# Last routing batch moved between tiles, two more weight buffers, and root groups of four from tile 40

## What was changed

Six places change. On ScalarE the exponentials of the last batch go from tile 4 to tile 6. On TensorE the counting matmuls of that batch go from tile 6 to tile 5. On VectorE routing step 6 goes from slot 16 to slot 12 (a tile has four slots), steps 9 to 16 go two to a slot, and step 27 goes from slot 37 to slot 29. The ring of expert weight buffers grows from 4 to 6, so each copy is issued two tiles further ahead. Row-root groups have four tiles from tile 40 on (before: from 48), and run two steps to a slot (before: only the last such group). The `finish` of those tiles is issued four tiles behind the group's end instead of six, and two to a tile from tile 40.

```diff
@@ -47,10 +47,10 @@
 NG = (NPOS + LOAD - 1) // LOAD
 ZN = 48
 ZS = 8
-WS = 4
+WS = 6
 YR = 24
 FR = 20
-ROOTS = (0, 8, 16, 24, 32, 40, 48, 52, 56, 60, 64, 68, NPOS)
+ROOTS = (0, 8, 16, 24, 32, 40, 44, 48, 52, 56, 60, 64, 68, NPOS)
 NR = len(ROOTS) - 1
 NRING = 4
 XR = 4
@@ -235,7 +235,7 @@
         zs = [e_reg[:, ROW * r:ROW * (r + 1)] for r in range(ZN)]
         hb = [u_reg[:, 8192 + 512 * r:8704 + 512 * r] for r in range(2)]
         hs = [u_reg[:, 9216 + 512 * r:9728 + 512 * r] for r in range(4)]
-        ws = [u_reg[:, 11264 + 512 * r:11776 + 512 * r].rearrange("p (m f) -> p m f", m=2) for r in range(WS)]
+        ws = [u_reg[:, at:at + 512].rearrange("p (m f) -> p m f", m=2) for at in (11264, 11776, 12288, 12800, 7168, 7680)]
         yt = [u_reg[:, 13312 + 128 * r:13440 + 128 * r] for r in range(YR)]
         fb = [u_reg[:, 4608 + 128 * r:4736 + 128 * r] for r in range(FR)]
         fill = o_reg[:, 6400:6400 + FILL * ROW].rearrange("p (j w) -> p j w", w=ROW)
@@ -584,7 +584,7 @@
                     turn(j // LOAD + 1)
                 if j >= 3:
                     down(j - 2)
-                if j == 6:
+                if j == 5:
                     count(NB - 1)
                 if j == 12:
                     spread_queue(NB - 1)
@@ -782,7 +782,7 @@
                             scale_page(m)
                     if j % LOAD == 2 and j // LOAD + 1 < NG:
                         keep_h(j // LOAD + 1)
-                if j == 4:
+                if j == 6:
                     exponentials(NB - 1)
                 for t in range(NPOS):
                     if F_AT[t] == j:
@@ -1305,12 +1305,11 @@
                     scale_logits(NB - 1)
                 elif 5 <= slot_at <= 10:
                     route(NB - 1, slot_at - 5)
-                elif 16 <= slot_at <= 37:
-                    route(NB - 1, slot_at - 10)
-                elif j == 13 and m == 2:
-                    route(NB - 1, 28)
+                elif slot_at >= 12:
+                    for s in LAST_STEPS.get(slot_at, ()):
+                        route(NB - 1, s)
                 for n in range(NR - 1):
-                    rate = 1 if n < NR - 2 else 2
+                    rate = 1 if ROOTS[n] < LATE else 2
                     for step in range(rate * (4 * (j - ROOTS[n + 1]) + m - 3), rate * (4 * (j - ROOTS[n + 1]) + m - 2)):
                         if 0 <= step <= RT_STEPS:
                             row_root(n, step)
@@ -1441,6 +1440,9 @@
 ROOT_STAGES = 12
 SCALE_OPS = 3
 ROOT_OPS = 2 + ROOT_STAGES - 1 + SCALE_OPS
+LAST_STEPS = dict(enumerate(((6,), (7,), (8,), (9, 10), (11, 12), (13, 14), (15, 16), (17,), (18,), (19,), (20,), (21,),
+                             (22,), (23,), (24,), (25,), (26,), (27,)), start=12))
+LAST_STEPS[54] = (28,)
 R_STEPS = (2, 1, 1, 2, 1, 1, 1, 2, 3, 1, 1, 1, 1, 1, 1, 2, 2, 2, 2, 2, 2, 3, 3, 1, 2, 3, 1, 2, 2)
 
 
@@ -1453,11 +1455,13 @@
 D_BANK = [(7, 5)[j % 2] if j < 16 else 5 + j % 3 for j in range(NPOS)]
 D_PREV = [max((i for i in range(j) if D_BANK[i] == D_BANK[j]), default=-1) for j in range(NPOS)]
 RT_STEPS = 12
+LATE = 40
 TURN_AT = 5
 F_AT = []
 for n in range(NR):
     for t in range(ROOTS[n], ROOTS[n + 1]):
-        F_AT.append(max(ROOTS[n + 1] + 6, F_AT[t - 1] + 1 if 0 < t < 48 else F_AT[t - 2] + 1 if t else 0))
+        F_AT.append(max(ROOTS[n + 1] + (6 if ROOTS[n] < LATE else 4),
+                        F_AT[t - 1] + 1 if 0 < t < LATE else F_AT[t - 2] + 1 if t else 0))
 G_AT = 6
 W_AT = 2
```

## The computation

```python
# x: 32 x 256 x 128, all float32; 8 experts, each 128 -> 256 -> 128
x = layernorm(x + ssm_block(x))            # projections, 4-tap convolution, state-space scan, gate
h = layernorm(x) * gamma + beta
shared = silu(h @ sw1.T) @ sw2.T           # every row
probs = softmax(h @ router.T)              # 8 experts
top_prob, top_idx = max(probs), argmax(probs)
routed = top_prob * (silu(h @ ew1[top_idx].T) @ ew2[top_idx].T)
out = layernorm(x + shared + routed)
```

## Baseline

| | before |
|---|---|
| median time, us | 396.27 |
| profiled execution, its own time, us | 394.75 |
| its span in the profile, us | 392.9 |
| TensorE matmul busy | 354.8 us, 90% |
| VectorE busy | 309.2 us, 79% |
| ScalarE busy | 249.7 us, 64% |
| GpSimd busy | 171.3 us, 44% |
| first and last matmul of the expert tiles start | 225.81 us, 371.93 us |
| last output scatter starts | 383.83 us |

### Profiler output for the unedited kernel

The page is one execution under the profiler, slowest core; times in us unless marked ns, Lnnn a source line. Parts: engine busy times, 40 slices in busy tenths (PEclk is TensorE's granted clock), DMA queues, the critical chain, the costliest instruction groups (busy, mean ns, idle before and its releaser), DMA issues. The chain is left out here.

```text
span 392.9 us, 8367 instructions
## 1 busy us (share of the span) xinstructions
PE 354.8 (90%) x2684; PEld 265.0 (67%) x2684; DVE 309.2 (79%) x1062; ACT 249.7 (64%) x504; POOL 171.3 (44%) x197
## 2 busy tenths in 40 slices
PE   8999999999999899969979896989999999999800
PEld 3444444444444377857758795979989999999800
DVE  7989986568877777889989686987777887888840
ACT  5999475545545479675556574547767777778520
POOL 2432342430100000002875785077777777657771
PEclk9999999999999999989998996999999999999965
DMA  5216591295420021211331421224233323321110
GB/s 158 82 21 134 129 149 24 83 258 218 168 84 2 3 81 55 67 41 42 95 104 43 117 64 44 69 58 103 64 98 101 89 79 91 81 57 49 54 54 13
DMA packets 46971, 32.69 MB, mean 83 GB/s; under 512 B 26720, under 2 KB 39776, under 8 KB 46928
## 3 DMA queue, kind: packets, MB, share of 16 engines
q1 hardware_dynamic: 41168, 18.04, 19.7%
q0 software_dynamic: 5184, 13.85, 9.9%
q10 hardware_dynamic: 576, 0.27, 0.2%
HBM read 16.20 MB, written 13.84 MB: 76 GB/s over the span
## 5 line engine op out<-in xcount | busy, mean ns | idle before, releaser
L1416 POOL DMA_INDIRECT sorted_rows<-t_reg,slot x64 | 66.5, 1040 | 76.1 <-DVE o_reg L1137 57.7
L1426 POOL DMA_INDIRECT out<-u_reg,e_reg x71 | 70.2, 989 | 28.1 <-ACT u_reg L773 14.4
L765 ACT ACTIVATE u_reg<-bank 128x512 f32<-128x512 f32 x71 | 42.3, 596 | 40.7 <-PE bank L555 40.3
L390 PE MATMUL bank<-work,late 128*128 128x512 f32 (+3 forms) x112 | 50.2, 590 | 0.0
L555 PE MATMUL bank<-u_reg 128*128 128x128 f32 x284 | 43.7, 277 | 1.3 <-DVE u_reg L1218 1.3
L1365 POOL TENSOR_TENSOR work<-work 128x512 f32<-128x512 f32 x18 | 23.0, 1278 | 49.3 <-DVE work L859 49.2
L566 PE MATMUL bank<-u_reg 128*128 128x128 f32 x284 | 43.8, 277 | 0.0
L552 PE MATMUL bank<-u_reg 128*128 128x128 f32 x284 | 43.8, 277 | 0.0
L569 PE MATMUL bank<-u_reg 128*128 128x128 f32 x284 | 43.8, 277 | 0.0
L494 PE MATMUL bank<-w_ext,work 128*128 128x136 f32 x256 | 41.8, 288 | 0.0
L390 PEld LDWEIGHTS bank<-work,late 128*128 128x128 f32 x112 | 21.2, 190 | 27.0 <-issue 26.0
(11 more groups left out here) (217 smaller groups left out, 719.9 us busy)
## 6 DMA issues: line engine op xcount, KB each, us to landing
work<-xT SPq DMA_DIRECT2D x32, 256.0 KB, 2.9
sorted_rows<-o_reg POOLq DMA_DIRECT2D x6, 792.0 KB, 4.1
e_reg<-sorted_rows SPq DMA_DIRECT2D x71, 66.0 KB
out<-u_reg,e_reg POOLq DMA_INDIRECT x71, 2.2
t_reg<-t_reg SPq DMA_DIRECT2D x8, 128.0 KB, 3.4
work<-ew SPq DMA_DIRECT2D x8, 128.0 KB, 4.0
t_reg<-ew SPq DMA_DIRECT2D x1, 1024.0 KB, 10.2
sorted_rows<-t_reg,slot POOLq DMA_INDIRECT x64, 2.4
```

Source lines behind the costliest of these rows:

```text
L390: mm(tap_columns(at, tap), w_taps[:, tap * P:(tap + 1) * P], seen_columns(xT_sb[k % XR], tap), start=(tap == 3), stop=False)
L765: af(hs[j % 4], bank[2 + j % 3][:, :], ACT.Silu).then_inc(S["d_act"], 1)
L1416: g.indirect_dma_start(sorted_rows, bass.IndirectOffsetOnAxis(ap=slot[:, t:t + 1], axis=0), z_rows[:, t, :], None).then_inc(S[f"scat{b}"], 16)
L1426: g.indirect_dma_start(out, bass.IndirectOffsetOnAxis(ap=zs[j % ZN][:, DM:DM + 1].bitcast(I32), axis=0), yt[j % YR], None).then_inc(S[f"d_ ...
```

## Measured

The kernel needs nearly the same time, 0.49% more.

The changed kernel took 396.75 us (median of 19 runs, 395.38 to 397.80) against 394.50 us for the kernel before (19 runs, 393.68 to 397.38). The ratio is 1.0049, 95% interval 1.0034 to 1.0064: slower by half a per cent, where 0.9% faster was forecast. The profiled execution took 395.87 us, its span is 394.1 us (before: 392.9).

The account below looks back on a forecast made before the run. In the expert tiles TensorE was taken as the bound. Gains of 2.5 us (routing stretch) and 0.8 us (page wait) summed to 3.3 us, with the tail hardly moving: 392.8 us predicted, range 389.5 to 396.0.

Parts of the forecast that it names:

- The early part: Routing of the last batch: 2.5 us net in the routing stretch plus 0.8 us at a page wait, 3.3 us gained.
- The counting matmuls of the last batch: On TensorE: start 3.8 us earlier, still waiting some 3.5 us for VectorE's mask, ready at about 239.4.
- VectorE become the limit in tiles 3 to 8: VectorE, with three or four steps per tile, gives back 1 to 2 us through the result banks.
- the spread of the queue: TensorE's routing stretch, including its 1.8 us wait for the queue's step: 2.5 us net gained.
- the first pages of the last batch: TensorE's 0.83 us page wait at 293.83 goes, as scatters start 3 to 5 us earlier: 0.8 us gained.
- The tail: End of the kernel: hardly moves; tile 64's scatter waited only 0.54 us, its root group already ran two steps to a slot.
- the late `finish`: Rival: ScalarE waits about 1 us per group, eight times; 398 us if half reach TensorE; slower by over 1%: chance 0.05.

Follow-up runs that it names:

- the late part alone: Kernel before with only groups of four from tile 40, two root steps to a slot, finish four tiles behind: 400.37 us, ratio 1.0126.
- the early part alone: Changed kernel with root groups, root rate and finish as before; exponentials, count, routing steps and six weight buffers as changed: 391.80 us, ratio 0.9911.

## Review

### Why the prediction was wrong

The prediction was 392.8 us, down from 396.27: 3.3 us from a faster routing of the last batch and nothing lost in the late tiles. The kernel took 396.75 us against 394.50 before in 19 runs each.

**The main cause of the loss: the outputs of the late tile groups are finished too early on ScalarE.** `finish` writes a tile's normalised rows and needs the reciprocal square roots (the roots) of its whole group from VectorE. The change issues it four tiles behind the group's end instead of six for the groups from tile 40 on, while the roots come hardly sooner. ScalarE then stands before the `finish`, the scaling of the next pages stands behind it in the same program, and TensorE waits for those pages. With that distance back at six and all else as changed, the kernel took 392.03 us against 395.18 for the kernel before; with the late part alone it took 400.37; with the late part left out, 391.80.

**The early part was right in sum, by other terms.** TensorE came 3.34 us earlier to the transposes of tile 50, where 3.3 us were forecast. The counting matmuls of the last batch were to start 3.8 us earlier and started 3.4 us earlier, after a wait of 3.07 us for VectorE's mask (about 3.5 forecast). How the lead grows, from the same matmuls in both traces:

- At tile 7 it is 0.34 us only (244.75 against 245.09): the waits for the weight copy and ScalarE's pages were exchanged for the one for VectorE.
- At the transposes of tile 10 it is 0.88 us (251.00 against 251.88). TensorE waited in neither kernel in between, but its clock was at the full level by tile 7 after, and before only in the course of that tile.
- At `down` in tile 11 it is 0.08 us (254.03 against 254.11). The forecast had VectorE become the limit in tiles 3 to 8 and give back 1 to 2 us through the result banks. That came, in tiles 10 and 11 and with 0.8 us: `down` of tile 8 waits until VectorE has added up tile 6, whose bank it uses, and `down` of tile 9 for tile 7. In tiles 3 to 8 such a wait shows once, with 0.27 us.
- Behind the spread of the queue it is 2.09 us, where I had put 2.5: the wait of 1.8 us for the queue's step is gone.
- Behind the first pages of the last batch it is 3.33 us, where I had put 0.8 us more. The gain of 1.24 us is what the weight loads of these transposes had waited before (0.21 and 1.02 us).

These rows of the kernel after show VectorE giving back its part:

```profile
251.35 0.34 DVE L1260 SCALAR_TENSOR_TENSOR u_reg<-bank,e_reg,u_reg 128x128 f32<-128x128 f32 x1
...
251.84 0.68 PE L566 MATMUL bank<-u_reg 128*128 128x128 f32 x4 [0.23 <-ACT u_reg L765]
...
253.54 0.34 DVE L1260 SCALAR_TENSOR_TENSOR u_reg<-bank,e_reg,u_reg 128x128 f32<-128x128 f32 x1
...
254.03 0.68 PE L566 MATMUL bank<-u_reg 128*128 128x128 f32 x4 [0.17 <-DVE u_reg L1260]
```

L1260 adds up a tile and frees its bank, L566 is `down`. Both weight loads start 0.12 us behind the end of L1260. For the first the profile names ScalarE, because an activation ended at 251.80; but that is tile 10's, and tile 8's had ended at 249.54.

So earlier counting by itself brought next to nothing by tile 11; the lead comes from the two later waits that the earlier routing removed.

**The tail was right.** From the start of the last matmuls to the start of the last scatter it took 12.3 us before and 12.2 after.

**The step that failed: the late `finish` got no term in the sum.** I named it as a rival and set it aside. I said that the finish would come two tiles sooner and the roots about one and a half, that ScalarE would wait about 1 us for each of eight groups, and that if this reached TensorE's activations in half of them the time would be 398 us; slower by over 1% got a chance of 5%. (1 us in four groups on top of the forecast 393 is 397, not 398.) The mechanism was that one. It cost 4.6 us where the sum had nothing; two sizes and the way were off.

The first is how much sooner the roots come. I took it from the slots: 13 steps, one to a slot, four slots to a tile, are 3.25 tiles; two to a slot are half of that, so 1.6 tiles or 2.9 us sooner. These are VectorE's rows of the kernel before, the first and last root step of tiles 52 to 55 and of 56 to 59:

```profile
349.94 0.17 DVE L1285 TENSOR_SCALAR late<-late 128x4 f32<-128x4 f32 x1
...
355.05 0.16 DVE L1299 SCALAR_TENSOR_TENSOR late<-late 128x4 f32<-128x4 f32 x1
...
357.47 0.29 DVE L1285 TENSOR_SCALAR late<-late 128x4 f32<-128x4 f32 x1
...
362.67 0.16 DVE L1299 SCALAR_TENSOR_TENSOR late<-late 128x4 f32<-128x4 f32 x1
```

And these are of the kernel after, with tiles 52 to 55, all engines in order of time:

```profile
346.96 0.17 DVE L1285 TENSOR_SCALAR late<-late 128x4 f32<-128x4 f32 x1
...
347.36 0.35 DVE L1254 SCALAR_TENSOR_TENSOR u_reg<-e_reg,bank 128x128 f32<-128x128 f32 x1
...
348.25 0.60 ACT L765 ACTIVATE u_reg<-bank 128x512 f32<-128x512 f32 x1 [0.52 <-PE bank L555]
...
349.81 0.35 DVE L1254 SCALAR_TENSOR_TENSOR u_reg<-e_reg,bank 128x128 f32<-128x128 f32 x1
...
351.48 0.14 DVE L1299 SCALAR_TENSOR_TENSOR late<-late 128x4 f32<-128x4 f32 x1
...
351.66 0.88 ACT L773 ACTIVATE u_reg<-u_reg,late 128x128 f32<-128x128 f32 x2 [2.82 <-DVE late L1299]
...
352.45 0.39 ACT L726 ACTIVATE e_reg<-e_reg 128x128 f32<-128x128 f32 x1
...
352.89 0.33 PE L525 MATMUL bank<-ident,e_reg 128*128 128x128 f32 x1 [0.89 <-ACT e_reg L726]
...
354.43 0.33 PE L525 MATMUL bank<-ident,e_reg 128*128 128x128 f32 x1 [1.21 <-ACT e_reg L726]
...
355.69 0.35 DVE L1254 SCALAR_TENSOR_TENSOR u_reg<-e_reg,bank 128x128 f32<-128x128 f32 x1 [2.64 <-PE bank L569]
```

L1285 is the first root step of a group, L1299 the last, L1254 adds the shared part of a tile. From the first step to the last it is 5.1 and 5.2 us before, and 4.5 us after: twice the rate bought about 0.6 us. A slot is no unit of time. The steps depend on each other and follow at about 0.2 us each, so a tile of VectorE with eight of them is longer: 2.45 us from one L1254 to the next (347.36 to 349.81), where TensorE's tile is 1.79 us.

The second is the slack. In the kernel before, the last root step of tiles 56 to 59 ends at 362.67 + 0.16 = 362.83 us, and ScalarE begins their finish here:

```profile
363.06 0.87 ACT L773 ACTIVATE u_reg<-u_reg,late 128x128 f32<-128x128 f32 x2
```

That is 0.2 us of slack. In the kernel that has the doubled rate and only the finish back at six tiles, it was 1.2 us for tiles 52 to 55 (the last root step ends at 351.67, the finish begins at 352.83). Two tiles sooner are 3.6 us, which leaves a wait of 3.6 - 1.2 = 2.4 us; measured were 2.82, 2.77 and 2.10 us for the groups from 52 to 63, against the 1 us that I had said, and 0.76 us for tiles 48 to 51. (Since the finish also went two to a tile from tile 40 instead of from 48, it came forward by more than two tiles there: by `F_AT` from tile 61 to 57 for tile 48 and from 63 to 60 for tile 52.) Both rows were in the trace of before; I did not set them side by side.

Then the way to TensorE. I thought of the activations, of which `down` needs one about two tiles behind its `up`; it is the pages. The last of four pages is scaled at the end of one ScalarE tile and transposed in the next TensorE tile. The rows above show it: the finish begins at 351.66, the page scaling behind it at 352.45, and the transpose that needs the page at 352.89, after 0.89 us. With the page scaling put ahead of the finish, and the finish still four tiles behind, the kernel took 393.63 us where the kernel before took 395.18. With the finish five tiles behind it took 393.87 against 394.59. The Trainium skill says in "PSUM — Partial Sum Buffer", section "Engine vs sequencer instructions", that the queues of ScalarE, VectorE and GpSimd are strict first in, first out; the trace agrees, since no page scaling or activation runs in the 2.82 us in which ScalarE waits.

The four waits of TensorE for pages after 335 us sum to 3.4 us, and those of its weight loads to 4.3 us, of the 4.6 us that were lost. The last 0.3 us went by the activations after all: the activation of the last tile stands in ScalarE's program behind the finish that had waited 2.10 us, and the last `down` waits for it.

```profile
371.64 0.58 ACT L765 ACTIVATE u_reg<-bank 128x512 f32<-128x512 f32 x1
...
372.27 0.52 PEld L566 LDWEIGHTS bank<-u_reg 128*128 128x128 f32 x4 [0.23 <-ACT u_reg L765]
```

What stays open: which piece of the early part (exponentials, count, routing steps, six buffers) brings how much was not run apart. And the traced pair differs by 1.1 us, the medians by 2.25; where the other executions of the changed kernel lose the rest no trace here shows.

### What to carry to other kernels

When a consumer is moved ahead in an engine's program, set its present start beside the end of what it needs in the trace: the gap is all that can be taken for nothing, and here it was 0.2 us (1.2 with the faster roots) for a move of 3.6. Don't convert slots or steps into time, but read first and last step from the rows; twice as many dependent steps to a slot gave 0.6 us, not the 2.9 that counting slots promised. And when an engine may stand, look at what comes behind in its program and has the least lead: put the work that feeds the bounding engine ahead of the work that only drains results.

### What the runs showed of the hardware

TensorE's granted clock fell to its lower level (1.2 of 2.4 GHz) around the count in every kernel looked at, but not always when the wait in front of the count ended. In the kernel after, the first counting matmuls behind a wait of 3.07 us already run slowly (0.93 us for two). With the finish back at six tiles, and the early part the same, the wait was 3.40 us and the same two took 0.59 us; only the matmuls that follow, from about 1 us after work had resumed, were slow:

```profile
240.39 0.59 PE L502 MATMUL bank<-o_reg,late 128*128 128x192 f32 x2 [3.40 <-DVE o_reg L1072]
240.82 0.49 PE L503 MATMUL bank<-o_reg,late 128*128 128x192 f32 x2
241.14 0.60 PE L505 MATMUL bank<-o_reg,late 128*128 128x192 f32 x2
241.54 1.06 PE L552 MATMUL bank<-u_reg 128*128 128x128 f32 x4
...
244.88 0.61 PE L569 MATMUL bank<-u_reg 128*128 128x128 f32 x4
```

With the early part alone the wait was 4.23 us, and there too the first two took 0.59 us and the slow ones followed. So the first matmuls behind a wait do not tell whether it cost the clock. To merge three shorter waits (1.03, 0.55 and 1.86 us before) into one of 3.07 us didn't keep the clock up, but about halved the slow time: in stretches of 2 us from 239 us on the granted clock was 0.59, 0.50, 0.50 and 0.70 before, and 0.73, 0.50 and 0.92 after.
